# An adaLN block with fp32-split matmuls: where stores, code loads and stage loads stand in the queues

## The chip, the cores and the metric

The kernel runs on one core of a Trainium2 chip. The metric is the device time of one execution in microseconds (us). Three runs of the kernel before took 1575.81, 1576.01 and 1576.27 us.

## The reference, cut to what matters

The input x has 4 batches of 512 rows of 1024 floats. A modulation of six rows per batch (silu(c) @ wmod) scales, shifts and gates two branches: a matmul with a block-masked weight ("attention"), and a gated feed-forward with hidden size 2752 whose weights are 4-bit codes, looked up in a table of 16 values and scaled per block of 64.

```python
h = _layernorm(x, axis=-1) * (1 + ca) + sa
x = x + ga * _L0_attn_ref(h, L0_attn_weight, L0_attn_mask)
h = _layernorm(x, axis=-1) * (1 + cb) + sb
x = x + gb * _L0_ffn_ref(h, L0_ffn_w1_q, ...)
# _L0_ffn_ref
w1, w2, w3 = dequant_nf4(w1_q, w1_scale), dequant_nf4(w2_q, w2_scale), dequant_nf4(w3_q, w3_scale)
h = jax.nn.silu(jnp.einsum('bsd,hd->bsh', x, w1)) * jnp.einsum('bsd,hd->bsh', x, w2)
return jnp.einsum('bsh,dh->bsd', h, w3)
```

## The kernel before, in words

**Arithmetic.** Every float operand is split into a high half (rounded to the matmul's format) and a low half (the rest), and each product is three matmuls: high by high, low by high, high by low. ScalarE or VectorE copies the high half, VectorE subtracts to get the low one. In the feed-forward most products go by Strassen's scheme: seven products m1 to m7 of sums of blocks in place of eight. Block sums of the weights are made by VectorE, those of the input too (x_sum, x_low, L1750 and L1756, with the high halves by ScalarE, L1226).

**Codes.** The table of 16 values is a chain of eight piecewise-linear steps ("lines", L1030). One line is one pass of ScalarE over the two weight tiles of a chunk of 128 hidden units; chunk n is decoded by `lines(n, first, last)`, and the codes land in one of two buffers, n % 2 (w_codes, the same bytes as w_raw).

**Stages.** (1) The modulation, then 16 row tiles of 128 go through layer norm, transposition, modulation, the attention matmul, the residual and the second layer norm. (2) For batches 0 and 1 of the tile order (8 tiles, e = 0 to 7) the second norm's output is transposed (`turn2`) and modulated (`input2`, tile buffer modulated 1, HM[1]) at once; the modulated tile is also stored to xm_d. (3) Chunks 0 to 2 are plain: twelve groups of 24 matmuls (L2208 to L2210). (4) Pass 0 of the up-projection takes chunks 3 to 20 in steps g = 0, 1, ... of seven products each (L2219 to L2221), three "open" (m1, m2, m5), two "middle" (m4, m3), two "close" (m7, m6), and then a tail of 64 units. It also transposes and modulates the other eight tiles (e = 8 to 15), one in every second chunk. (5) Pass 1 takes all 21 chunks and the tail for the other half of the rows, with weights reloaded from t_d, while ScalarE decodes the down-projection's weights. (6) The down projection, seven products of 8 tiles.

**What sets the order.** There is no scheduler: each engine's program is written out by hand, and each waits by semaphores. Around the change:
- SP issues nearly all DMAs in one queue, in its written order. `load_codes(n, w)` (L574) loads the codes of a chunk, `store_sum` (L714) and `store_part` (L708) store block sums and blocks of the weights, `load_stage` (L669) loads 1 MB of the modulated input back for the x sums, `store_weight` (L720) stores pass 0's sums, `load_weight_up` (L726) loads pass 1's, `store_h_up` (L739) stores a product h. A wait in one of them holds up everything behind it.
- ScalarE issues the stores of tiles e = 0 to 7 itself (L1122), between modulation and the high half.
- VectorE's `sums(n)` (L1418) makes five sums in four buffers, so the fifth waits until the first is stored. `combine` (L1387) scales a decoded chunk, `finish` adds its halves.
- ScalarE's `copy_up` (L1240) takes m2 and m4 of a step out of PSUM; TensorE's m4 waits for the copy of m2, its m7 for that of m4. Step g's two products h are h(g, 1), left in up_left_then_c, and h(g, 0), left in up_gate.
- TensorE's `up_product` waits for the low half of the weight, in a pass's first step for the low half of x too, and for the first m1 also for the plain chunks' product h.

## Time and profile before

| what | value |
|---|---|
| median of three runs | 1576.01 us (1575.81 to 1576.27) |
| the profiled execution | 1576.27 us, span 1574.5 us |
| TensorE busy (PE) | 1508.0 us, 96% |
| VectorE busy (DVE) | 1130.9 us, 72% |
| ScalarE busy (ACT) | 942.6 us, 60% |
| mean granted clock of TensorE | 0.984 |
| DMA | 362.78 MB, mean 230 GB/s |
| chain that ended last | PE 79%, DMA 9%, DVE 5%, ACT 3% |

The span is what the profiler saw of the execution; the run's own time is 1.8 us longer. "Busy" counts the time an engine executes; matmuls overlap, so a busy TensorE is not one at its peak. The chain that ended last runs back from the last instruction, at each step to what released it. A time in a row is counted from the start of the span.

### The profile page before, as it was taken

The numbers are of one execution on the slowest core, as the hardware profiler recorded it, in microseconds if no ns is written. First come the engines' busy times: TensorE is split into PE (matmuls) and PEld (weight loads), VectorE is DVE, ScalarE is ACT, GpSimd is POOL, SyncE is SP. The second block draws the span as 40 slices with busy tenths as digits, with TensorE's granted clock in tenths as the row PEclk, the third lists the DMA queues.
The fourth block names the chain that finished last, engine by engine and source line by source line (L and its number), as shares of the span: only waits on it lengthen the run. The fifth ranks groups of instructions, "written<-read, shape, count | busy, mean of one in ns | idle before, by whom it ended". The sixth has DMA issues, their size and how long they took to land.

```text
span 1574.5 us, 19233 instructions
## 1 busy us (share of the span) xinstructions
PE 1508.0 (96%) x6984; PEld 1237.6 (79%) x6984; DVE 1130.9 (72%) x1750; ACT 942.6 (60%) x1089; POOL 5.5 (0%) x10
## 2 busy tenths in 40 slices
PE   4999998798999999998999999999989999999999
PEld 3688887677888888886887787887878888888887
DVE  5687785698888888859655565655675757956994
ACT  3475676799999999833876687873243432333220
POOL 0000000000000000000000000000000000000000
PEclk9999999799999999999999999999999999999999
DMA  9976434666666666554467767676676958947973
GB/s 366 371 255 229 147 121 146 248 208 208 224 222 212 208 207 194 179 200 147 161 202 239 241 205 237 210 239 235 217 270 231 368 200 297 345 160 270 397 277 124
DMA packets 188191, 362.78 MB, mean 230 GB/s; under 512 B 15392, under 2 KB 82368, under 8 KB 187072
## 3 DMA queue, kind: packets, MB, share of 16 engines
q1 hardware_dynamic: 179648, 357.35, 66.0%
q10 hardware_dynamic: 8448, 4.20, 0.9%
q8 instruction: 56, 0.92, 0.2%
q14 instruction: 39, 0.32, 0.1%
HBM read 258.16 MB, written 103.32 MB: 230 GB/s over the span
## 4 chain that ended last, share of the span: by engine, by line
PE 79%; DMA 9%; DVE 5%; ACT 3%; issue 2%; SPq 1%; ACTq 0%; DVEq 0%
PE ps L2219 13%; PE ps L2221 13%; PE ps L2220 13%; PE ps L2293 9%; PE ps L2292 9%; PE ps L2294 9%; PE ps L2125 3%; PE ps L2126 3%; PE ps L2127 3%; DMA wmod<-wmod 2%; DMA w_scale<-w3s 2%; DMA up_weight_raw<-t_d 2%; PE ps L2080 2%; PE ps L2063 1%; ACT modulated L1075 1%
## 5 line engine op out<-in xcount | busy, mean ns | idle before, releaser
L2219 PE MATMUL ps<-x_m_hi,up_weight_hi 128*128 128x512 f32 x972 | 381.8, 393 | 21.1 <-ACT up_left_then_c L1240 11.6
L2220 PE MATMUL ps<-x_m_lo,up_weight_hi 128*128 128x512 f32 x972 | 379.8, 391 | 0.0
L2221 PE MATMUL ps<-x_m_hi,up_weight_lo 128*128 128x512 f32 x972 | 379.7, 391 | 0.0
L1030 ACT ACTIVATE w_raw<-w_raw 128x2048 f32<-128x2048 f32 (+1 forms) x147 | 275.6, 1875 | 3.5
L2292 PE MATMUL ps<-t_hi,s_hi 128*128 128x512 f32 x616 | 240.9, 391 | 4.8 <-DVE s_lo L1929 4.8
L2293 PE MATMUL ps<-t_lo,s_hi 128*128 128x512 f32 x616 | 240.6, 391 | 0.0
L2294 PE MATMUL ps<-t_hi,s_lo 128*128 128x512 f32 x616 | 240.4, 390 | 0.0
L2219 PEld LDWEIGHTS ps<-x_m_hi,up_weight_hi 128*128 128x128 f32 x972 | 183.6, 189 | 63.0 <-issue 20.2
L1332 ACT ACTIVATE s_hi<-s_raw 128x1408 fp32r<-128x1408 f32 x56 | 77.4, 1382 | 240.4 <-DVE s_raw L1924 196.8
L2221 PEld LDWEIGHTS ps<-x_m_hi,up_weight_lo 128*128 128x128 f32 x972 | 183.5, 189 | 38.5
L2220 PEld LDWEIGHTS ps<-x_m_lo,up_weight_hi 128*128 128x128 f32 x972 | 183.7, 189 | 37.7
L1465 DVE TENSOR_TENSOR up_weight_lo<-up_weight_raw,up_weight_hi 128x512 fp32r<-128x512 f32 x241 | 155.9, 687 | 55.8 <-ACT up_weight_hi L1231 41.2
L1042 ACT ACTIVATE w_raw<-w_raw 128x1024 f32<-128x1024 f32 (+1 forms) x154 | 163.1, 1059 | 4.0
L2292 PEld LDWEIGHTS ps<-t_hi,s_hi 128*128 128x128 f32 x616 | 116.3, 189 | 30.0 <-DVE s_lo L1929 5.6
L2294 PEld LDWEIGHTS ps<-t_hi,s_lo 128*128 128x128 f32 x616 | 116.2, 189 | 24.1
L2293 PEld LDWEIGHTS ps<-t_lo,s_hi 128*128 128x128 f32 x616 | 116.2, 189 | 24.0
L1759 DVE TENSOR_TENSOR up_left_then_c<-ps,up_left_then_c 128x512 f32<-128x512 f32 x117 | 80.6, 689 | 44.0 <-PE ps L2221 36.9
L2125 PE MATMUL ps<-attn_w_hi,attn_in_hi 128*128 128x512 f32 x256 | 102.2, 399 | 0.6 <-DVE attn_in_lo L1557 0.3
L1455 DVE CAST up_weight_hi<-up_weight_raw 128x512 fp32r<-128x512 f32 x175 | 67.8, 422 | 48.4 <-DMA up_weight_raw<-t_d 48.2
L2127 PE MATMUL ps<-attn_w_hi,attn_in_lo 128*128 128x512 f32 x256 | 100.2, 391 | 0.0
L2126 PE MATMUL ps<-attn_w_lo,attn_in_hi 128*128 128x512 f32 x256 | 100.2, 391 | 0.0
L1929 DVE TENSOR_TENSOR s_lo<-s_raw,s_hi 128x1408 fp32r<-128x1408 f32 x56 | 90.7, 1620 | 4.7 <-ACT s_hi L1332 4.7
(147 smaller groups left out, 1968.5 us busy)
## 6 DMA issues: line engine op xcount, KB each, us to landing
s_raw<-h_d SPq DMA_DIRECT2D x96, 704.0 KB, 5.8
up_weight_raw<-t_d SPq DMA_DIRECT2D x150, 256.0 KB, 5.2
wmod<-wmod SPq DMA_DIRECT2D x12, 2048.0 KB, 15.4
t_d<-up_weight_raw SPq DMA_DIRECT2D x91, 256.0 KB, 2.9
t_raw<-w_d SPq DMA_DIRECT2D x88, 256.0 KB, 6.1
w_codes<-w12q SPq DMA_DIRECT2D x41, 512.0 KB, 4.7
w_d<-w_raw SPq DMA_DIRECT2D x22, 512.0 KB, 3.7
t_raw<-w_d SPq DMA_DIRECT2D x22, 512.0 KB, 8.9
```

Of the source, the lines that this page charges most:

```text
L1030: act.activation(RAW2[n % 2][:, cols], RAW2[n % 2][:, cols] if j else RQ2[n % 2][:, cols], ACT.Prelu, bias=bias, scale=sign, alpha=slope). ...
L1042: act.activation(E3[p][0:rows, :], (E3 if j else E3Q)[p][0:rows, :], ACT.Prelu, bias=bias, scale=sign, alpha=slope).then_inc(w3_line, 1)
L1465: dve.tensor_tensor(TT[i][1], src, TT[i][0].bitcast(F32), ALU.subtract).then_inc(t_ready, 1)
L2125: pe.matmul(acc, AH[par][:, c, :], WH[:, c, cols], start=(c == 0), stop=False)
L2126: pe.matmul(acc, AH[par][:, c, :], WL[:, c, cols], start=False, stop=False)
L2127: last = pe.matmul(acc, AL[par][:, c, :], WH[:, c, cols], start=False, stop=(c == C - 1))
L2219: pe.matmul(acc, th[:, k, :], xh[:, k, :], start=(first and k == 0), stop=False, skip_group_check=onto)
L2220: pe.matmul(acc, th[:, k, :], xl[:, k, :], start=False, stop=False, skip_group_check=onto)
L2221: last = pe.matmul(acc, tl[:, k, :], xh[:, k, :], start=False, stop=(stop and k == HALF_C - 1), skip_group_check=onto)
L2292: pe.matmul(acc, SH[p][:, k, :], TH[place(i)][k][:], start=(k == 0), stop=False)
L2293: pe.matmul(acc, SH[p][:, k, :], TL[place(i)][k][:], start=False, stop=False)
L2294: last = pe.matmul(acc, SL[p][:, k, :], TH[place(i)][k][:], start=False, stop=(k == HC - 1))
```

## The change

It moves work between queues and within them; no arithmetic is added or left out.

- The stores of modulated tiles 0 to 7 go from ScalarE's queue to SP's: tile t - 10 in the loop over the row tiles at t = 10 to 15, tiles 6 and 7 after it.
- Two of pass 0's four stage loads are issued after tile 6's store has landed, ahead of the part stores; the other two after tile 7's.
- The codes of chunk 3 are loaded after the sums of chunk 2 instead of those of chunk 1, those of chunk 4 after the plain chunks' loop.
- Tiles 8 to 15 are turned in chunks 4 to 11, one in each, instead of in every second chunk from 4 to 18.
- All four of pass 1's stage loads are issued behind the last weight stores and h stores of chunk 20, in place of three at the start of that chunk's part and one after it.
- h(g, 0) is left in and stored from up_c instead of up_gate: `copy_up` of m4 then waits for the store of the last h(g, 0), and VectorE's c11 for the last h only.
- ScalarE runs two lines of chunk 1 instead of four ahead of tile 7, the x halves m1, m4 and m3 ahead of all lines of chunk 3, and cuts chunk 4's lines elsewhere. At the end of pass 0 it does pass 1's open weights after x m4.
- VectorE makes h(0, 0) of the plain chunks ahead of chunk 1's weights, spreads the tail's weight halves over chunk 20, and at the end of pass 0 takes x m5 and x m4 ahead of the open weights.

```diff
@@ -461,7 +461,7 @@
     def turned_in(c):
-        return HALF_TILES + (c - LN2_AT) // 2 if LN2_AT <= c < LN2_AT + 2 * HALF_TILES and (c - LN2_AT) % 2 == 0 else None
+        return HALF_TILES + c - LN2_AT if LN2_AT <= c < LN2_AT + HALF_TILES else None
 
@@ -658,7 +658,8 @@
                 sp.wait_ge(modulated2, e + 1)
-                sp.wait_ge(half_modulated, e - SHARED_FROM + 1)
+                if e >= SHARED_FROM:
+                    sp.wait_ge(half_modulated, e - SHARED_FROM + 1)
                 for d in range(2):
@@ -670,6 +671,8 @@
                 k = t % TPB
+                if t >= 10:
+                    store_modulated(t - 10)
                 sp.wait_ge(x2_made, t + 1)
@@ -736,7 +739,7 @@
                 sp.wait_ge(h_made, made(g, b))
-                sp.dma_start(h_rows(c, 2 * pas + b), (UF + UG)[i][:].rearrange("p (t k) -> p t k", k=P)).then_inc(h_stored[i], 16)
+                sp.dma_start(h_rows(c, 2 * pas + b), (UF + [UC21])[i][:].rearrange("p (t k) -> p t k", k=P)).then_inc(h_stored[i], 16)
 
@@ -786,16 +789,21 @@
 
+            store_modulated(6)
             sp.wait_ge(gated, TILES)
...
                 load_codes(2, w)
+            sp.wait_ge(xm_stored[1], xm_stores(6))
+            for d in range(2):
+                load_stage(0, d, 0)
             for w in range(2):
                 store_part(0, w, w)
+            store_modulated(HALF_TILES - 1)
             sp.wait_ge(xm_stored[1], xm_stores(HALF_TILES - 1))
-            for d, b in ((0, 0), (1, 1), (1, 0), (0, 1)):
-                load_stage(0, d, b)
+            for d in (1, 0):
+                load_stage(0, d, 1)
             for name in SUM_NAMES:
@@ -804,8 +812,9 @@
                     store_sum(n, name)
-                load_codes(n + 2, 0)
-                load_codes(n + 2, 1)
+                if n == 2:
+                    load_codes(3, 0)
+                    load_codes(3, 1)
                 for b in range(2):
@@ -832,25 +841,14 @@
 
+            load_codes(4, 1)
+            load_codes(4, 0)
             for d in range(2):
...
             codes_after(PLAIN)
-            def pure_stores(n, w):
-                return 16 * sum(2 if k == FULL else 1 for k in range(2 - n % 2, n + 1, 2) if w == 0 or k < FULL)
-
             for c in range(PLAIN, FULL):
                 g = step_of(0, c)
-                if c == FULL - 1:
-                    for i in range(2):
-                        sp.wait_ge(xm_stored[i], xm_stores(TILES - 2 + i))
-                    for b in (1, 0):
-                        load_stage(1, b, 1)
-                    sp.wait_ge(sum_made, UP_SUMS.index((g, "m6")) + 1)
-                    sp.wait_ge(t_ready, READY.index((g, "m3")) + 1)
-                    for w in range(2):
-                        sp.wait_ge(pure_stored[w], pure_stores(FULL - 1, w))
-                    load_stage(1, 1, 0)
                 weights_io(step_of(0, c + 1), c + 1)
@@ -858,23 +856,25 @@
                 codes_after(c + 1)
-                if c < FULL - 1 and has_previous(g):
+                if has_previous(g):
                     for b in (1, 0):
...
 
-            gl, tail, first = LAST_STEP[0], TAILS[0], step_of(1, 0)
-            sp.wait_ge(t_ready, READY.index((tail, "m2")) + 1)
-            for w in range(2):
-                sp.wait_ge(pure_stored[2 + w], pure_stores(FULL, w))
-            load_stage(1, 0, 0)
+            for i in range(2):
+                sp.wait_ge(xm_stored[i], xm_stores(TILES - 2 + i))
+            for d, b in ((0, 1), (1, 1), (0, 0), (1, 0)):
+                if (d, b) == (0, 0):
+                    sp.wait_ge(sum_made, len(UP_SUMS))
+                    sp.wait_ge(t_ready, READY.index((TAILS[0], "m2")) + 1)
+                    for i in range(4):
+                        sp.wait_ge(pure_stored[i], 16 * len(range(2 - i // 2, FULL + (1 if i == 2 else 0), 2)) + (16 if i == 2 else 0))
+                load_stage(1, d, b)
             for i in range(NSLOT):
                 sp.wait_ge(t_moved[i], 16 * sum(weight_pass(k) == 0 and needs_sum(*WEIGHTS[k]) for k in range(i, len(WEIGHTS), NSLOT)))
-            for name in OPEN:
+            first = step_of(1, 0)
+            for name in OPEN + MIDDLE + CLOSE:
                 load_weight_up(first, name)
-            for b in (1, 0):
-                store_h_up(gl - 1, b)
-            for name in MIDDLE + CLOSE:
-                load_weight_up(first, name)
+            gl, tail = LAST_STEP[0], TAILS[0]
             store_h_up(tail, 0)
@@ -1117,10 +1117,6 @@
                         act.wait_ge(half_modulated, e - SHARED_FROM + 1)
-                    for d in range(2):
-                        row = (2 * b + d) * P
-                        act.dma_start(xm_d[row:row + P, :].rearrange("p (c t) -> p c t", c=HALF_C)[:, :, cols],
-                                      HM[1][:, HALF_C * d:HALF_C * (d + 1), :]).then_inc(xm_stored[1], 16)
                     act.activation(HH[:, b, :, cols], HM[1][:], ACT.Copy).then_inc(high2, 1)
@@ -1199,7 +1195,7 @@
             root(1, TILES - 1)
-            lines(1, 0, 4)
+            lines(1, 0, 2)
             input2(HALF_TILES - 1)
@@ -1231,17 +1227,14 @@
             def copy_up(g, name):
-                dst = UF[g % 2] if name == "m2" else UC21
+                dst, key = (UF[g % 2], (g, 1)) if name == "m2" else (UC21, (g, 0))
                 act.wait_ge(up_m_done, up_done(g, name))
-                if name == "m2":
-                    act.wait_ge(h_stored[h_buffer((g, 1))], stored_before(g, 1))
-                elif g:
-                    act.wait_ge(h_made, made(g - 1, 0))
+                act.wait_ge(h_stored[h_buffer(key)], stored_before(*key))
                 act.activation(dst[:], ps[:, up_bank(g, name), :], ACT.Copy).then_inc(up_copied, 1)
...
                 if g < 0:
-                    dst = (UF + UG)[h_buffer((g, b))]
+                    dst = (UF + [UC21])[h_buffer((g, b))]
                     act.wait_ge(up_m_done, up_done(g, 2 * b + 1))
@@ -1256,24 +1249,23 @@
 
-            lines(1, 4)
+            lines(1, 2)
             silu(0, 0)
...
             silu(1, 0)
-            lines(3, 0, 3)
             for name in ("m1", "m4", "m3"):
...
             silu(1, 1)
-            lines(3, 3)
+            lines(3)
             silu(2, 0)
-            lines(4, 0, 4)
+            lines(4, 0, 3)
             silu(2, 1)
-            lines(4, 4, 6)
+            lines(4, 3, 5)
             x_high(0, "m7")
             x_high(0, "m6")
-            lines(4, 6)
+            lines(4, 5)
             for c in range(PLAIN, FULL):
@@ -1294,13 +1286,13 @@
             x_high(1, "m1")
+            silu_up(tail, 0)
             x_high(1, "m2")
-            silu_up(tail, 0)
-            for name in OPEN:
-                weight_high_up(step_of(1, 0), name)
             silu_up(g, 0)
...
             x_high(1, "m4")
+            for name in OPEN:
+                weight_high_up(step_of(1, 0), name)
             silu_up(tail, 1)
@@ -1775,7 +1767,7 @@
                 if g:
-                    dve.wait_ge(h_stored[2], stored_before(g, 0))
+                    dve.wait_ge(h_made, made(g - 1, 0))
                 else:
@@ -1788,7 +1780,7 @@
                 if g < 0:
-                    dst = (UF + UG)[h_buffer((g, b))]
+                    dst = (UF + [UC21])[h_buffer((g, b))]
                     dve.wait_ge(h_stored[h_buffer((g, b))], stored_before(g, b))
@@ -1797,12 +1789,12 @@
                     dve.wait_ge(up_copied, 2 * g + 2)
-                    dve.tensor_tensor(UG[0][:], UG[0][:], UC21[:], ALU.mult).then_inc(h_made, 1)
+                    dve.tensor_tensor(UC21[:], UG[0][:], UC21[:], ALU.mult).then_inc(h_made, 1)
 
             sums(0)
+            make_h(0, 0)
             finish(1, 0)
             finish(1, 1)
-            make_h(0, 0)
             sums(1)
@@ -1834,9 +1826,6 @@
                     weight_sum(nxt, "m2")
-                    split_up(nxt, ("m4",))
-                    split_up(nxt, ("m3",))
-                    split_up(nxt, ("m2",))
                 else:
@@ -1849,16 +1838,13 @@
                     finish_c11(g - 1)
-                if n < FULL:
-                    split_up(nxt, ("m4",))
+                split_up(nxt, ("m4",))
                 if has_previous(g):
                     finish_c22(g - 1)
-                if n < FULL:
-                    split_up(nxt, ("m3",))
+                split_up(nxt, ("m3",))
                 if has_previous(g):
                     make_h_up(g - 1, 1)
-                if n < FULL:
-                    split_up(nxt, CLOSE)
+                split_up(nxt, ("m2",) if n == FULL else CLOSE)
                 if has_previous(g):
@@ -1868,14 +1854,14 @@
             make_h_up(tail, 0)
-            x_sum(1, "m4")
             finish_c22(gl)
...
             make_h_up(gl, 0)
+            x_low(1, "m5")
+            x_sum(1, "m4")
             split_up(first, OPEN)
-            x_low(1, "m5")
+            make_h_up(tail, 1)
             x_low(1, "m4")
-            make_h_up(tail, 1)
             x_sum(1, "m3")
```

**SP, in the plain chunks.** Before, from the last two sum stores of chunk 1 on: w_codes_79 are the codes of chunk 3, combined the block sums, h_tile a plain chunk's h, w_raw_80 chunk 2.

```order
L714 DMA t_d<-combined_92 128x512
L714 DMA t_d<-combined_93 128x512
L574 DMA w_codes_79<-w12q 128x1024 x2
L733 DMA h_d<-h_tile_88 128x4x128
L733 DMA h_d<-h_tile_89 128x4x128
L708 DMA t_d<-w_raw_80 128x512
L580 DMA w_scale_84<-w12s 128x1x128
L708 DMA t_d<-w_raw_80 128x512
```

After the change, from the h stores behind the sums of chunk 1 on:

```order
L736 DMA h_d<-h_tile_88 128x4x128
L736 DMA h_d<-h_tile_89 128x4x128
L711 DMA t_d<-w_raw_80 128x512
L580 DMA w_scale_84<-w12s 128x1x128
L711 DMA t_d<-w_raw_80 128x512
L580 DMA w_scale_85<-w12s 128x1x128
L717 DMA t_d<-combined_94 128x512
L717 DMA t_d<-combined_95 128x512
L717 DMA t_d<-combined_92 128x512
L717 DMA t_d<-combined_93 128x512
L717 DMA t_d<-combined_94 128x512
L574 DMA w_codes_79<-w12q 128x1024 x2
```

The codes of chunk 3 have moved behind chunk 2's part stores, scale loads and five sum stores.

**SP, at the end of pass 0.** Before, from the stores of chunk 18's h on: ffn_in_raw_db is a 1 MB stage (half d, batch b), w_raw_81 the tail's weights, t_d where pass 1's weights lie.

```order
L739 DMA h_d<-up_left_then_c_1_162 128x4x128
L739 DMA h_d<-up_gate_164 128x4x128
L669 DMA ffn_in_raw_11_160<-xm_d 128x2048
L669 DMA ffn_in_raw_01_159<-xm_d 128x2048
L669 DMA ffn_in_raw_10_158<-xm_d 128x2048
L708 DMA t_d<-w_raw_81 128x512 x2
L720 DMA t_d<-up_weight_raw 128x512
L669 DMA ffn_in_raw_00_157<-xm_d 128x2048
L726 DMA up_weight_raw<-t_d 128x512 x3
L739 DMA h_d<-up_left_then_c_0_161 128x4x128
L739 DMA h_d<-up_gate_164 128x4x128
```

After the change:

```order
L742 DMA h_d<-up_left_then_c_1_162 128x4x128
L742 DMA h_d<-up_c_163 128x4x128
L711 DMA t_d<-w_raw_81 128x512 x2
L723 DMA t_d<-up_weight_raw 128x512
L742 DMA h_d<-up_left_then_c_0_161 128x4x128
L742 DMA h_d<-up_c_163 128x4x128
L670 DMA ffn_in_raw_01_159<-xm_d 128x2048
L670 DMA ffn_in_raw_11_160<-xm_d 128x2048
L670 DMA ffn_in_raw_00_157<-xm_d 128x2048
L670 DMA ffn_in_raw_10_158<-xm_d 128x2048
L729 DMA up_weight_raw<-t_d 128x512 x7
```

Three stage loads have moved from before the tail's stores to behind them and behind chunk 19's h stores; the fourth moved with them.

**VectorE, at the start of pass 1.** Before, from the first x sum on: x_m_raw is an x sum, x_m_lo a low half, up_weight_lo (x3) the low halves of pass 1's open weights.

```order
L1750 TENSOR_TENSOR x_m_raw<-ffn_in_raw_00_157,ffn_in_raw_11_160 128x2048
L1756 TENSOR_TENSOR x_m_lo<-x_m_raw,x_m_hi 128x2048
L1756 TENSOR_TENSOR x_m_lo<-ffn_in_raw_00_157,x_m_hi 128x2048
L1759 TENSOR_TENSOR up_gate_164<-ps,up_left_then_c_1_162 128x512
L1793 MEMSET up_left_then_c_0_161 64x512
L1794 TENSOR_TENSOR up_left_then_c_0_161<-up_left_then_c_0_161,ps 64x512
L1750 TENSOR_TENSOR x_m_raw<-ffn_in_raw_10_158,ffn_in_raw_00_157 128x2048
L1759 TENSOR_TENSOR up_left_then_c_1_162<-ps,up_left_then_c_1_162 128x512
L1797 TENSOR_TENSOR up_left_then_c_1_162<-up_gate_165,up_left_then_c_1_162 128x512
L1800 TENSOR_TENSOR up_gate_164<-up_gate_164,up_c_163 128x512
L1465 TENSOR_TENSOR up_weight_lo<-up_weight_raw,up_weight_hi 128x512 x3
L1756 TENSOR_TENSOR x_m_lo<-ffn_in_raw_11_160,x_m_hi 128x2048
```

After the change:

```order
L1742 TENSOR_TENSOR x_m_raw<-ffn_in_raw_00_157,ffn_in_raw_11_160 128x2048
L1748 TENSOR_TENSOR x_m_lo<-x_m_raw,x_m_hi 128x2048
L1748 TENSOR_TENSOR x_m_lo<-ffn_in_raw_00_157,x_m_hi 128x2048
L1751 TENSOR_TENSOR up_gate_164<-ps,up_left_then_c_1_162 128x512
L1785 MEMSET up_left_then_c_0_161 64x512
L1786 TENSOR_TENSOR up_left_then_c_0_161<-up_left_then_c_0_161,ps 64x512
L1751 TENSOR_TENSOR up_left_then_c_1_162<-ps,up_left_then_c_1_162 128x512
L1789 TENSOR_TENSOR up_left_then_c_1_162<-up_gate_165,up_left_then_c_1_162 128x512
L1792 TENSOR_TENSOR up_c_163<-up_gate_164,up_c_163 128x512
L1748 TENSOR_TENSOR x_m_lo<-ffn_in_raw_11_160,x_m_hi 128x2048
L1742 TENSOR_TENSOR x_m_raw<-ffn_in_raw_10_158,ffn_in_raw_00_157 128x2048
L1457 TENSOR_TENSOR up_weight_lo<-up_weight_raw,up_weight_hi 128x512 x3
```

The low half from stage 11 (x m5) now stands ahead of the open weights, and so does the second x sum, whose high half ScalarE now makes ahead of the weights' high halves.

## Rows read from the trace of the kernel before

**Rows 1.** who TensorE (PE) waited for: us in all, times, longest, over the whole span.

```profile
PE ps L2219 <- ACT up_left_then_c L1240: 11.6, 3, 6.2
PE ps L2208 <- DVE w_lo L1398: 6.8, 1, 6.8
```

**Rows 2.** timeline of PE: start, us, line, out<-in; [idle before, releaser].

```profile
297.57 0.76 PE L2208 MATMUL ps<-ffn_in_hi,w_hi 128*128 128x512 f32 x1 [6.82 <-DVE w_lo L1398]
...
343.89 0.39 PE L2219 MATMUL ps<-x_m_hi,up_weight_hi 128*128 128x512 f32 x1
...
358.41 0.77 PE L2219 MATMUL ps<-x_m_hi,up_weight_hi 128*128 128x512 f32 x1 [6.20 <-ACT up_left_then_c L1240]
...
714.12 0.50 PE L2219 MATMUL ps<-x_m_hi,up_weight_hi 128*128 128x512 f32 x1 [0.63 <-DVE up_weight_lo L1465]
...
727.41 0.77 PE L2219 MATMUL ps<-x_m_hi,up_weight_hi 128*128 128x512 f32 x1 [4.83 <-ACT up_left_then_c L1240]
...
737.99 0.50 PE L2219 MATMUL ps<-x_m_hi,up_weight_hi 128*128 128x512 f32 x1 [2.07 <-DVE up_weight_lo L1465]
```

**Rows 3.** windows: length, busy (x instructions) of PE, PEld, DVE, ACT, POOL, granted clock, DMA.

```profile
276.72:283.10 6.38, 6.38 (x15) 5.00 (x16) 4.71 (x6) 6.27 (x5) 0.00 (x0) 0.52 0.61 209
343.90:352.20 8.30, 8.30 (x37) 6.56 (x35) 8.02 (x10) 8.00 (x5) 0.00 (x0) 1.00 0.76 232
```

**Rows 4.** timeline of ScalarE (ACT), first transition.

```profile
310.86 1.92 ACT L1030 ACTIVATE w_raw<-w_codes 128x2048 f32<-128x2048 int32 x1 [4.25 <-DMA w_codes<-w12q]
...
344.47 3.70 ACT L1226 ACTIVATE x_m_hi<-ffn_in_raw 128x2048 fp32r<-128x2048 f32 x2
...
357.69 0.58 ACT L1240 ACTIVATE up_left_then_c<-ps 128x512 f32<-128x512 f32 x1
```

**Rows 5.** timeline of VectorE (DVE), first transition.

```profile
293.61 0.69 DVE L1418 TENSOR_TENSOR combined<-w_raw_first,w_raw_first 128x512 f32<-128x512 f32 x1 [12.14 <-DMA t_d<-combined]
...
305.02 6.69 DVE L1750 TENSOR_TENSOR x_m_raw<-ffn_in_raw,ffn_in_raw 128x2048 f32<-128x2048 f32 x3
...
333.82 2.35 DVE L1387 SCALAR_TENSOR_TENSOR w_raw<-w_raw,w_scale 128x1024 f32<-128x1024 f32 x2
```

**Rows 6.** timeline of the SyncE queue (SPq): DMA issues, first transition.

```profile
279.33 2.29 SPq L669 DMA_DIRECT2D ffn_in_raw<-xm_d  x4
...
304.96 0.88 SPq L574 DMA_DIRECT2D w_codes<-w12q  x2
...
326.56 0.89 SPq L574 DMA_DIRECT2D w_codes<-w12q  x2
```

**Rows 7.** timelines of ACT, then DVE, in one chunk of pass 0.

```profile
560.05 0.60 ACT L1240 ACTIVATE up_c<-ps 128x512 f32<-128x512 f32 x1 [0.27 <-DVE up_gate L1800]
...
566.00 0.60 ACT L1240 ACTIVATE up_left_then_c<-ps 128x512 f32<-128x512 f32 x1 [1.08 <-PE ps L2221]
...
580.01 0.60 ACT L1240 ACTIVATE up_c<-ps 128x512 f32<-128x512 f32 x1
...
559.87 2.35 DVE L1387 SCALAR_TENSOR_TENSOR w_raw<-w_raw,w_scale 128x1024 f32<-128x1024 f32 x2
...
566.00 0.69 DVE L1437 TENSOR_TENSOR up_weight_raw<-w_raw 128x512 f32<-128x512 f32 x1 [1.18 <-PE ps L2221]
...
579.23 0.68 DVE L1800 TENSOR_TENSOR up_gate<-up_gate,up_c 128x512 f32<-128x512 f32 x1
```

**Rows 8.** tile up_gate stored from SP in 575 to 582 us (one store).

```profile
DMA to landing us min/median/max: 4.6/4.6/4.6
```

**Rows 9.** tile ffn_in_raw from SP, 677.4 to 679 us (three loads).

```profile
DMA to landing us min/median/max: 5.4/7.3/10.7
```

**Rows 10.** timeline of DVE, second transition.

```profile
692.77 0.69 DVE L1465 TENSOR_TENSOR up_weight_lo<-up_weight_raw,up_weight_hi 128x512 fp32r<-128x512 f32 x1 [11.42 <-DMA t_d<-up_weight_raw]
...
698.36 2.29 DVE L1750 TENSOR_TENSOR x_m_raw<-ffn_in_raw,ffn_in_raw 128x2048 f32<-128x2048 f32 x1 [0.71 <-DMA ffn_in_raw<-xm_d]
...
704.90 2.28 DVE L1756 TENSOR_TENSOR x_m_lo<-ffn_in_raw,x_m_hi 128x2048 fp32r<-128x2048 f32 x1
```

## The prediction

> **What bounds the kernel now.** I read the page first: TensorE is busy 96% of the 1574.5 us span, ScalarE 60%, VectorE 72%. So time is won or lost only where TensorE stands still, or runs slowly after it stood. The list of who TensorE waited for shows few such places [rows 1], and its timeline shows where they lie [rows 2]: 6.82 us at 297.57 (the low half of chunk 1's weights), 6.20 us at 358.41 (ScalarE's copy of m2 out of PSUM), 4.83 us at 727.41 (the same copy in pass 1) and 2.07 us at 737.99. They are in two transitions, attention to feed-forward (260 to 360) and pass 0 to pass 1 (690 to 740), and the change works on both. After a stop of this length the granted clock is 0.52, the lower of the two levels, 1.2 GHz: 15 matmuls take 6.38 us, where 37 take 8.30 at 1.00 [rows 3]. So such a stop costs some 14 x (0.425 - 0.224) = 2.8 us more.
>
> Then I read, engine by engine, who is late in a transition. In the first, ScalarE decodes weights: eight passes ("lines") of 1.92 us over a chunk's two weight tiles [rows 4]. It stood 4.25 us for the codes of chunk 3, loaded at 304.96, and from then on it is nearly continuously busy until the copy at 357.69 that TensorE waits for. ScalarE's decoding is the end of the first transition; VectorE's and the queue's times count as far as they hold it up.
>
> **The first transition, before chunk 3.** The change takes the stores of modulated tiles off ScalarE and puts them in SP's queue, loads two of the four input stages earlier, and runs two lines instead of four ahead of the last tile. VectorE's fifth sum of chunk 0 waited 12.14 us, to 293.61, for a store [rows 5] that SP had issued behind four 1 MB stage loads [rows 6]. Now two loads stand ahead of it. One load is about 3 us (three took 5.4, 7.3 and 10.7 us to land [rows 9]), so 6 us less. Against it, the last tile's store now waits in SP behind the two early loads and the two part stores, where ScalarE had issued it at once, and both the sums and the last loads wait for its landing: I take 3 us more. Net the fifth sum is 3 us earlier, about 290.5. A product h (0.6 us) now goes ahead of chunk 1's weights, so TensorE's stop ends at 295.1 instead of 297.57. Bounds: 6 us earlier (no cost of the store) to 3 later (the loads gain nothing).
>
> By the rule of the Trainium skill (DMA: Bandwidth & Descriptors, Queues, rings and completion order) each DMA engine takes turns between the queue rows it has work for, so ScalarE's own row did not stand behind SP's loads and SP's does. That speaks for the loss of 3 us and against the move; no row here times such a store behind loads.
>
> **The codes of chunk 3: the first large term.** They were loaded at 304.96, before the sums of chunk 2. Now they stand behind chunk 2's five sum stores, where chunk 4's codes stood, at 326.56 [rows 6]. Chunk 2's sums cannot move forward much, as VectorE works without a pause through x sums (6.69 us for the first three [rows 5]) and chunk 2's weights. With the 3 us gained the load goes out at 323.5. From issue to ScalarE's first line it took 310.86 - 304.96 = 5.9 us, so decoding of chunk 3 starts at 329.4 and ends after 8 x 1.92 = 15.4 us at 344.8. In the trace VectorE takes up chunk 3 at 333.82 [rows 5] and TensorE gets the first product at 343.89, 10.1 us later; now that is 344.8 + 10.1 = 354.9. TensorE arrives at 295.1 + (343.89 - 297.57) = 341.4, so it stops for 13.5 us where it had not stopped.
> ScalarE goes on from 344.8: a silu (0.5), chunk 4's lines (15.4), a silu (0.5), two x halves (3.7 [rows 4]), two lines of chunk 5 (3.8), the copy (0.6): 369.3, and TensorE follows at 369.4. It was 358.41. The lost time is 11.0 us; the stop for this copy stays (it is about 4 us), so the slow clock after it stays too. The extra slow stretch at 354.9 is hidden in front of the copy. Bounds from those of the fifth sum: 8 to 17 us.
>
> **Steady chunks.** The eight later tiles are turned in chunks 4 to 11 one after another, no longer in every second chunk. The transposes, eight tiles of modulation on ScalarE and VectorE and the loads are the same in number: 0. But h for half 0 is now stored from the buffer up_c, which ScalarE's next copy writes. That copy waited for VectorE's h only (0.27 us, at 560.05); now it waits until the store has landed, 4.6 us after issue with the codes ahead of it [rows 8]. The loop is: VectorE from the scaling at 559.87 to h at 579.91, 20.0 us less 2.3 of waits for TensorE (1.18 at 566.00 and two shorter); the store 4.7; ScalarE from copy to copy 19.96 less 1.08 of waiting [rows 7], 18.9. This goes round in two chunks: 41.3, so 20.6 us a chunk, against 19.96 of TensorE with a transpose. That is 0.7 us of lag in each of eight chunks, 5.3 in all. The cover is the time between the copy and TensorE's need of it, some 3.5 us when the loop starts. I take 1.6 us; the bounds are 0 (the lag fits in the cover) and 9 (a landing of 4.6 also in the chunks without a transpose). Queued behind that copy are a silu, the lines and the copy of m2.
>
> The Trainium skill (DMA: Bandwidth & Descriptors, Anatomy of one DMA) fits a DMA as about 2.0 us plus the bytes at 436 GB/s. For 256 KB that gives an estimate of 2.6 us, the loop would take 19.6 us a chunk, and the term would be 0; the row has 4.6 us, as the codes lie in front, and I go by the row.
>
> **The second transition: the second large term.** In the trace three of pass 1's stage loads went out from 677.4 on [rows 9], the last only when VectorE was past 693.4, and VectorE began x m1 at 698.36 [rows 10]. The early loads had a price, 11.42 us in which VectorE waited for the small store queued behind them. Now all four go out after the last h stores of the step before. Without the 11.42 us stall that h is ready at 695.4 (it needs TensorE's m6 of that step, which is eight products of 2.7 us before the end at 713.5, so about 691.5; VectorE then has a subtraction, a weight half pair, two products h and the tail's half pair, 0.4 to 0.7 us each), so the loads start at 695.8. The first sum needs the third load; of three loads in a row the third landed 10.7 us after its own issue, 11.7 after the first one's. So x m1 starts at 708, 9.6 us later. Bounds: 705 (all at the page's best rate, about 370 GB/s) and 712.
> From x m1's start to TensorE's m1 it was 714.12 - 698.36 = 15.8 us. The new order puts in this stretch, ahead of the weights' low halves, x m5's low half (2.2, by the 2.28 of 704.90), the high half of x m4 (1.9) and one weight half (0.6) that were done beside it: 20.5 us. TensorE starts pass 1 at 728.5, 14.4 us later. Three products take 8.2 + 2.8 us on the slow clock, to 739.4. Here something is given back: the copy (4.83 us of stop in the trace) is ready at 739.2 and its stop goes, so m4 starts 12.1 us later than in the trace. Then VectorE has the same chain as before (x m3, two x sums, close and open halves), and the next chunk's products start 12.4 us late, at 750.4 instead of 737.99, after a stop of 4.5 us which may bring the slow clock again: up to 2.8 more. I take 14. Bounds 9 to 19.
>
> **Sum.** The profiled execution took 1576.27 us, 0.26 above the median of 1576.01. 11.0 + 1.6 + 14 = 26.6, so 1602.9, or 1602.6 against the median: I say 1603. Pass 1 has slack on ScalarE, and the down projection is not changed.
>
> **The rivals.**
> 1. The store of h holds ScalarE in all steady chunks (upper bound, 9 instead of 1.6): 1576 + 11 + 9 + 14 = 1610. For it: the loop of 20.6 us; against it: chunks without a transpose give ScalarE 1.5 us less work (no modulation) and so a shorter loop.
> 2. Only the codes cost. The stage loads land early or TensorE's other waits give the time back: 1576 + 11 + 0 to 2 = 1588. For it: 11.42 us of stall go; against it: the stage loads are now issued 18 us later than the first three were.
> 3. Faster. The two VectorE stalls (12.14 and 11.42 us) and 16 DMA issues on ScalarE go, and the late loads are hidden. Then the first stop is 2.5 us shorter and the second transition's stops, 4.83 + 2.07 and 2.8 of slow clock, go: about 1564. It decides from where the codes of chunk 3 are issued by 310 (341.4 - 10.1 - 15.4 - 5.9); after the sums of chunk 2 that is 13 us out of reach.
>
> **How the numbers follow.** The forecast has 0.60, rival 1 0.17, rival 2 0.15, rival 3 0.03; 0.05 is left for other losses and for a wash. The range is 1588 to 1616: 26.6 with all lower bounds is 17 less a little (1593, and rival 2 at 1588), with the upper ones short of all at once 40. What differs by less than 0.2% (3 us) can't be told from no change here. Faster 0.04, same 0.02, slower 0.94.
>
> **What would show it.** Right: a TensorE stop of 10 to 16 us just before the first product of the up-projection, with the releaser VectorE's h; ScalarE waiting for codes until about 329; TensorE's m4 at about 369; at the end of pass 0 a stop of 10 to 18 us before pass 1's m1, with VectorE waiting for a stage load until about 720 in the new run's time. Wrong: chunk 3's lines begin before 320, or the second stop is under 5 us, or repeated stops for the copy of m2 in chunks 4 to 20 (rival 1).

## The result and the profile after

The changed kernel takes 1627.36 us (median of four runs, 1624.24 to 1628.27) against 1576.14 us of the kernel before on the same chip: a ratio of 1.032 [1.0303, 1.0338], 51 us slower. The forecast was 1603 in a range of 1588 to 1616. Both transitions came out near their terms; the steady chunks of pass 0, priced at 1.6 us, cost 26.7.

First the timeline of TensorE (PE) in the changed kernel, its longer stops and the last product of pass 0; columns are start, duration, engine, line, operation, and in brackets the stop just before with what ended it.

```profile
297.29 0.77 PE L2194 MATMUL ps<-ffn_in_hi,w_hi 128*128 128x512 f32 x1 [13.11 <-DVE w_lo L1390]
...
356.34 0.77 PE L2205 MATMUL ps<-x_m_hi,up_weight_hi 128*128 128x512 f32 x1 [13.17 <-DVE h_tile L1730]
...
370.80 0.76 PE L2205 MATMUL ps<-x_m_hi,up_weight_hi 128*128 128x512 f32 x1 [4.40 <-ACT up_left_then_c L1233]
...
430.49 0.47 PE L2205 MATMUL ps<-x_m_hi,up_weight_hi 128*128 128x512 f32 x1 [2.14 <-ACT up_c L1233]
...
453.65 0.47 PE L2205 MATMUL ps<-x_m_hi,up_weight_hi 128*128 128x512 f32 x1 [1.34 <-ACT up_c L1233]
...
478.40 0.77 PE L2205 MATMUL ps<-x_m_hi,up_weight_hi 128*128 128x512 f32 x1 [4.54 <-ACT up_c L1233]
...
501.52 0.47 PE L2205 MATMUL ps<-x_m_hi,up_weight_hi 128*128 128x512 f32 x1 [0.90 <-ACT up_c L1233]
...
526.00 0.47 PE L2205 MATMUL ps<-x_m_hi,up_weight_hi 128*128 128x512 f32 x1 [4.32 <-ACT up_c L1233]
...
571.20 0.56 PE L2205 MATMUL ps<-x_m_hi,up_weight_hi 128*128 128x512 f32 x1 [3.95 <-ACT up_c L1233]
...
752.19 0.39 PE L2207 MATMUL ps<-x_m_hi,up_weight_lo 128*128 128x512 f32 x1
...
767.07 0.79 PE L2205 MATMUL ps<-x_m_hi,up_weight_hi 128*128 128x512 f32 x1 [14.49 <-DVE up_weight_lo L1457]
...
788.88 0.50 PE L2205 MATMUL ps<-x_m_hi,up_weight_hi 128*128 128x512 f32 x1 [3.83 <-DVE up_weight_lo L1457]
```

Three marks on this timeline divide the loss: the first product m4 behind the copy stop in chunk 3, the last product of pass 0, and the products of the next chunk of pass 1. Before, they stood at 358.41, 713.10 and 737.99 [rows 2] (713.10 is the start of the last product of pass 0); after, at 370.80, 752.19 and 788.88. So the first transition lost 12.4 us, the rest of pass 0 (354.69 to 381.39) 26.7, and the second transition (24.89 to 36.69) 11.8. That is 50.9; pass 1 and the down projection add 4.4 more in the two profiled executions (1631.59 - 1576.27 = 55.3).

Who TensorE waited for, over the whole span of the changed kernel (us in all, times, longest). The wait for mask_column lies at the kernel's start and is nearly the same in both; behind it, the list of the kernel before was led by ScalarE's copy of m2 with 11.6 us [rows 1], and no copy into up_c stood in it. The first line is of the kernel before, the others of the changed one:

```profile
PE ps L2150 <- DVE mask_column L1638: 16.0, 1, 16.0
...
PE ps L2205 <- DVE up_weight_lo L1457: 18.3, 2, 14.5
PE ps L2205 <- ACT up_c L1233: 17.2, 6, 4.5
PE ps L2136 <- DVE mask_column L1630: 16.4, 1, 16.4
PE ps L2205 <- DVE h_tile L1730: 13.2, 1, 13.2
PE ps L2194 <- DVE w_lo L1390: 13.1, 1, 13.1
```

And four windows of 80 us of pass 0 (window, its length, busy us and instructions of TensorE, of its weight loads, of VectorE, ScalarE and GpSimd, the granted clock, the DMA share, GB/s), and behind them the second window in the kernel before:

```profile
380.00:460.00 80.00, 76.52 (x346) 63.40 (x345) 62.31 (x110) 64.97 (x56) 0.00 (x0) 0.98 0.62 205
460.00:540.00 80.00, 70.24 (x305) 57.77 (x304) 59.73 (x109) 63.37 (x57) 0.00 (x0) 0.94 0.54 177
540.00:620.00 80.00, 75.96 (x331) 62.44 (x330) 61.28 (x105) 68.99 (x53) 0.00 (x0) 0.98 0.59 187
620.00:700.00 80.00, 80.00 (x354) 66.24 (x354) 67.83 (x116) 71.25 (x50) 0.00 (x0) 1.00 0.59 188
...
460.00:540.00 80.00, 80.00 (x363) 66.51 (x362) 69.27 (x121) 74.61 (x59) 0.00 (x0) 1.00 0.67 214
```

The first three lose 17.3 us of busy time and, at 0.98, 0.94 and 0.98 of the clock, by estimate another (0.02 + 0.06 + 0.02) x 80 = 8.0: 25.3 of the 26.7 us. The fourth, behind the last turned tile, loses nothing. Both engines that feed TensorE are busy less than 90% there: this is a loop of waits, not an engine that is full.

**The loop.** One round of it on ScalarE (ACT), VectorE (DVE), SP's queue, and ScalarE again:

```profile
452.91 0.60 ACT L1233 ACTIVATE up_c<-ps 128x512 f32<-128x512 f32 x1 [4.38 <-DMA h_d<-up_c]
...
457.66 0.58 ACT L1233 ACTIVATE up_left_then_c<-ps 128x512 f32<-128x512 f32 x1
...
477.66 0.60 ACT L1233 ACTIVATE up_c<-ps 128x512 f32<-128x512 f32 x1 [5.95 <-DMA h_d<-up_c]
...
458.35 1.49 DVE L1751 TENSOR_TENSOR up_left_then_c<-ps,up_left_then_c 128x512 f32<-128x512 f32 x2 [1.11 <-ACT up_left_then_c L1233]
...
466.82 0.68 DVE L1792 TENSOR_TENSOR up_c<-up_gate,up_c 128x512 f32<-128x512 f32 x1
...
467.41 0.96 SPq L574 DMA_DIRECT2D w_codes<-w12q  x2
468.43 0.43 SPq L742 DMA_DIRECT2D h_d<-up_left_then_c  x1
468.90 1.22 SPq L742 DMA_DIRECT2D h_d<-up_c  x1
```

ScalarE copies m4 into up_c at 452.91 and, a silu and two lines later, m2 at 457.66. VectorE waits for that second copy (1.11 us), works nine microseconds without a pause to h at 467.5, SP issues the store behind 1 MB of codes at 468.90, and it lands just before 477.66, when ScalarE, idle for 5.95 us, may copy the next m4. One chunk is one round: 4.75 + 9.8 + 1.4 + 8.8 = 24.75 us, against 19.96 of TensorE. This is the longest; the seven rounds from 405.48 to 570.46, each with a turned tile, took 21.9 to 24.75 us, 23.6 in the mean. The whole span shows the same wait in its list of groups (busy us, mean ns, idle before and its releaser), first in the changed kernel, then in the one before:

```profile
L1233 ACT ACTIVATE up_c<-ps 128x512 f32<-128x512 f32 x39 | 23.3, 598 | 131.2 <-DMA h_d<-up_c 131.2
...
L1240 ACT ACTIVATE up_c<-ps 128x512 f32<-128x512 f32 x39 | 22.8, 585 | 17.2 <-DVE up_gate L1800 17.2
```

Before, this copy waited for VectorE's h only, 0.27 us in the chunk of [rows 7].

### The profile page after: what moved, and what is told of

It is laid out like the page before. It is cut to its first block, busy times and chain, and to the rows that moved or that the text cites. A ratio compares the mean times of both kernels' runs of the same rounds, so it can differ in the third digit from the quotient of the medians.

```text
span 1629.8 us, 19234 instructions
## 1 busy us (share of the span) xinstructions
PE 1516.3 (93%) x6984; PEld 1242.1 (76%) x6984; DVE 1128.8 (69%) x1750; ACT 938.8 (58%) x1089; POOL 5.5 (0%) x10
## 4 chain that ended last, share of the span: by engine, by line
PE 39%; DMA 7%; DVE 4%; issue 2%; ACT 1%; SPq 1%; DVEq 0%; ACTq 0%
PE ps L2278 8%; PE ps L2279 8%; PE ps L2280 8%; PE ps L2205 5%; PE ps L2206 5%; PE ps L2207 5%; DMA h_d<-up_c 2%; DMA w_scale<-w3s 2%; DMA up_weight_raw<-t_d 2%; DMA w_d<-w_raw 1%; DVE up_weight_lo L1457 1%; DVE up_left_then_c L1751 1%; DVE w_raw L1873 1%; DMA ffn_in_raw<-xm_d 1%; DVE x_m_raw L1742 1%
## 5 line engine op out<-in xcount | busy, mean ns | idle before, releaser
L2205 PE MATMUL ps<-x_m_hi,up_weight_hi 128*128 128x512 f32 x972 | 387.2, 398 | 62.2 <-DVE up_weight_lo L1457 18.3
L2206 PE MATMUL ps<-x_m_lo,up_weight_hi 128*128 128x512 f32 x972 | 385.2, 396 | 0.0
L2207 PE MATMUL ps<-x_m_hi,up_weight_lo 128*128 128x512 f32 x972 | 384.6, 396 | 0.0
L1447 DVE CAST up_weight_hi<-up_weight_raw 128x512 fp32r<-128x512 f32 x175 | 67.6, 421 | 48.7 <-DMA up_weight_raw<-t_d 48.7
L1233 ACT ACTIVATE up_c<-ps 128x512 f32<-128x512 f32 x39 | 23.3, 598 | 131.2 <-DMA h_d<-up_c 131.2
```

The lines of the kernel that those rows point to most:

```text
L2205: pe.matmul(acc, th[:, k, :], xh[:, k, :], start=(first and k == 0), stop=False, skip_group_check=onto)
L2206: pe.matmul(acc, th[:, k, :], xl[:, k, :], start=False, stop=False, skip_group_check=onto)
L2207: last = pe.matmul(acc, tl[:, k, :], xh[:, k, :], start=False, stop=(stop and k == HALF_C - 1), skip_group_check=onto)
```

## The experiments

Every kernel is read by the same three marks on TensorE's timeline, in its profiled execution; ratios are against the kernel before on the same chip, and differences between kernels of two chips are taken from the ratios, times 1576. "m4" is the start of m4 behind the copy stop, "pass 0" the time from there to the last product of pass 0, "second" from there to the next chunk's products in pass 1.

| kernel | median us | ratio [95%] | m4 | pass 0 | second |
|---|---|---|---|---|---|
| before | 1576.14 | | 358.41 | 354.7 | 24.9 |
| after | 1627.36 | 1.032 [1.0303, 1.0338] | 370.80 | 381.4 | 36.7 |
| e1 h in up_gate | 1602.93 | 1.016 [1.0145, 1.0175] | 370.73 | 356.1 | 36.3 |
| e2 before, h in up_c | 1589.71 | 1.0072 [1.0055, 1.0089] | 358.59 | 365.3 | 26.7 |
| e3 tiles alternate | 1609.90 | 1.0205 [1.019, 1.022] | 371.25 | 362.4 | 36.2 |
| e4 before, tiles each chunk | 1578.58 | 1.0001 [0.9992, 1.0011] | 356.70 | 356.8 | 24.9 |
| e5 codes early | 1616.15 | 1.0236 [1.0216, 1.0257] | 362.62 | 377.1 | 36.1 |
| e6 e1 and e5 | 1594.91 | 1.0099 [1.0084, 1.0115] | 363.64 | 356.4 | 36.1 |
| e7 before, codes late | 1596.28 | 1.0108 [1.009, 1.0126] | 376.31 | 355.9 | 24.9 |
| e8 h ahead of the codes | 1615.21 | 1.0233 [1.0218, 1.0248] | 371.26 | 367.8 | 36.3 |
| e9 before, stages late | 1584.18 | 1.0044 [1.003, 1.0058] | 357.85 | 355.4 | 31.7 |
| x1 four sums first | 1571.79 | 0.9952 [0.9935, 0.9968] | 354.06 | 354.6 | 24.7 |
| x4 five sums first | 1572.29 | 0.9961 [0.9946, 0.9977] | 351.66 | 356.6 | 24.9 |
| x5 x4, weights first | 1570.94 | 0.9945 [0.9926, 0.9965] | 351.70 | 354.8 | 23.2 |

### The store of h: e1 to e4

e1 is the changed kernel with h of half 0 in up_gate again, so that the copy of m4 waits for VectorE only:

```diff
-                dve.tensor_tensor(UC21[:], UG[0][:], UC21[:], ALU.mult).then_inc(h_made, 1)
+                dve.tensor_tensor(UG[0][:], UG[0][:], UC21[:], ALU.mult).then_inc(h_made, 1)
```

(with the store's source and the waits that go with either buffer).

> The changed kernel with h(g, 0) made in and stored from up_gate again, as before; all else as changed. Theory A (a loop of one chunk through the store of h: copy of m4, copy of m2, VectorE's work up to h(g, 0), its store's landing, the next copy of m4): TensorE's stops at m7 in pass 0 go, with their slow clock, 26 to 31 us less than the changed kernel's 1627, so 1596 to 1601. Theory B (the traffic and the extra work of turning a tile in every chunk): 1620 or more, the stops stay. Theory C (ScalarE has no lead because chunk 3's codes came late): 1620 or more.

It took some 25 us less than the change (1.032 less 1.016), nearly all in pass 0 (381.4 to 356.1), with tiles still turned in eight chunks in a row and the codes still late: the loop through the store is the missed term. What is left, 1602.93 and so just above the theory's 1601, is the two transitions.

e2 is the reverse: the kernel before with that one edit.

> The kernel before with h(g, 0) made in and stored from up_c, and nothing else changed: tiles turned in every second chunk, codes early. Theory A: the copy of m4 waits for the store in every chunk; the loop binds in chunks with a tile, so 5 to 15 us more than 1576. Theory B: within 3 us of 1576, as nothing is turned more often. Theory C: within 3 us of 1576, as the codes are early.

The edit alone costs 11.3 us (ratio 1.0072), and pass 0 grows by 10.6 (its profiled execution, 1595.22 us, was the longest of the four, so the marks of this row are on the high side). ScalarE waits for the store there too; over 380 to 700:

```profile
ACT up_c L1237 <- DMA h_d<-up_c: 37.2, 11, 5.0
```

So less than half of the 26.7 us comes from the buffer by itself. e3 and e4 ask for the rest: e3 is the changed kernel with tiles turned in every second chunk as before, e4 the kernel before with tiles turned in eight chunks in a row.

```diff
-        return HALF_TILES + c - LN2_AT if LN2_AT <= c < LN2_AT + HALF_TILES else None
+        return HALF_TILES + (c - LN2_AT) // 2 if LN2_AT <= c < LN2_AT + 2 * HALF_TILES and (c - LN2_AT) % 2 == 0 else None
```

> The changed kernel with tiles 8 to 15 turned in every second chunk, as before; h still in up_c and codes still late. Theory A: half of the chunks lose the tile's 1.4 us and its 1 MB of traffic ahead of the store, so some 10 to 18 us less than 1627. Theory B: all 27 us go, 1600. Theory C: 1625 to 1630, unchanged.

> The kernel before with tiles 8 to 15 turned in chunks 4 to 11, one each; h in up_gate. Theory A: within 3 us of 1576. Theory B: 1595 or more. Theory C: within 3 us of 1576.

Turning in a row costs nothing where h leaves from up_gate (e4, 1.0001), and 18 us (1.032 less 1.0205) where it leaves from up_c (after 381.4, e3 362.4 in pass 0). In e3 TensorE stops for the copy in every second chunk only, from 446.78 on: five stops of 0.6 to 1.6 us, 40 us apart. ScalarE's copies of m4 in e3 show why:

```profile
527.18 0.60 ACT L1233 ACTIVATE up_c<-ps 128x512 f32<-128x512 f32 x1 [4.72 <-DMA h_d<-up_c]
...
544.77 0.60 ACT L1233 ACTIVATE up_c<-ps 128x512 f32<-128x512 f32 x1 [0.33 <-DMA h_d<-up_c]
...
568.03 0.60 ACT L1233 ACTIVATE up_c<-ps 128x512 f32<-128x512 f32 x1 [4.46 <-DMA h_d<-up_c]
```

The round with a tile takes 23.3 us (544.77 to 568.03), nearly as long as in the changed kernel; the one without takes 17.6 and gives the lag back. Two chunks together take 40.1 to 40.9 us between 405.90 and 608.52, against 39.0 of TensorE (521.05 to 560.05, copy to copy, in the kernel before). With a tile in each chunk nothing gives the lag back: there, two chunks took 46.4 to 47.9 us between 405.48 and 547.18. The two edits are cheap one by one (0 and 11 us) and cost 25 together (the changed kernel less e1, which turns in a row too).

### The landing of the store: e8

The changed kernel with SP issuing h ahead of the next codes:

```diff
-                codes_after(c + 1)
                 if has_previous(g):
                     for b in (1, 0):
                         store_h_up(g - 1, b)
+                codes_after(c + 1)
```

> The changed kernel, but SP issues the two stores of h in the chunks of pass 0 ahead of the next codes, not behind them. h is still in up_c. Theory (the loop copy of m4, copy of m2, VectorE's nine microseconds to h, issue behind the codes, landing 5.3 to 8.7 us behind their traffic, is what costs 26 us): issue and landing fall to 0.5 + 2.9 to 4, the loop to some 18 to 19.5 us, below TensorE's 19.96; ScalarE's waits for the store fall from 49 to under 25 us, the stops of TensorE for the copy into up_c go, and the time is 1601 to 1608. Rival 1 (the place in the queue does not matter, the landing is long because all sixteen DMA engines are loaded): landing stays over 5, time 1620 to 1628. Rival 2 (the codes, now issued only when h is made, come late for ScalarE's decoding): ScalarE waits over 3 us a chunk for the codes, time over 1615 with stops of TensorE for weights.

It gained 14 us (1.032 less 1.0233), 13.6 of them in pass 0: between the theory and its rivals, and neither holds alone. The median of the landing fell from 7.1 to 4.0 us between 380 and 600, and ScalarE's wait for the store, between 380 and 700, from 48.7 to 11.1 us; but the codes, now behind h, came late, and ScalarE waited 25.9 us for them there, 1.7 a chunk. A round of e8, on SP and ScalarE:

```profile
464.10 0.54 SPq L742 DMA_DIRECT2D h_d<-up_left_then_c  x1
464.68 0.62 SPq L742 DMA_DIRECT2D h_d<-up_c  x1
465.41 2.34 SPq L574 DMA_DIRECT2D w_codes<-w12q  x2
...
470.95 0.60 ACT L1233 ACTIVATE up_c<-ps 128x512 f32<-128x512 f32 x1 [2.49 <-DMA h_d<-up_c]
471.44 0.59 ACT L1247 ACTIVATE up_gate<-ps 128x512 f32<-128x512 f32 x1
474.52 1.91 ACT L1030 ACTIVATE w_raw<-w_codes 128x2048 f32<-128x2048 int32 x1 [2.48 <-DMA w_codes<-w12q]
```

The wait for h is 2.49 us where it had been 5.95, and ScalarE now waits 2.48 us for the codes. Moving the store gave back about half of the loss, net of this new wait; what the place behind the codes costs by itself this run does not separate.

### The codes: e5, e6, e7

e5 is the changed kernel with the codes of chunks 3 and 4 loaded ahead of the sums, as before; e6 is e1 and e5 together; e7 the kernel before with only this move.

```diff
-                if n == 2:
-                    load_codes(3, 0)
-                    load_codes(3, 1)
+                load_codes(n + 2, 0)
+                load_codes(n + 2, 1)
...
-            load_codes(4, 1)
-            load_codes(4, 0)
```

> The changed kernel with one part undone: the codes of chunks 3 and 4 are loaded before the sums of chunks 1 and 2 again. Theory (the late codes set the end of the first transition, and are worth 11 to 12 us there, independent of what follows): ScalarE no longer waits 9.67 us for the codes at 331, TensorE's stop of 13.17 us in front of chunk 3 shrinks to under 2 us, m4 starts at about 359, and the time falls by 11 to 12 us to about 1616. Rival (the loop through the store of h takes back what TensorE gains, since ScalarE and VectorE enter the steady chunks with less lead): TensorE's stops for ScalarE's copy into up_c grow from 17 to over 22 us and the time falls by under 6 us, to 1621 or more.

> The changed kernel with two parts undone: h of half 0 in up_gate again and the codes of chunks 3 and 4 early. What is left of the change is the second transition, the stores of modulated tiles in SP's queue, the order of lines and the turning of tiles in eight chunks in a row. Theory (three separate losses, of 12, 26 and 12 us): 1603 less 12, about 1591, with the only long stop, of 14 us, in front of pass 1's first product. Rival (the parts are not additive, a loss is held by another): 1600 or more, if something else stands where the codes stood, or 1580 or less, if the second transition's loss came from the lost lead.

> The kernel before with one part of the change: the codes of chunks 3 and 4 are loaded behind the sums of the next chunk. Theory (this move is the first transition's loss by itself): ScalarE waits for the codes of chunk 3 until about 332, TensorE stops some 13 us in front of chunk 3, m4 starts near 372, and the steady chunks give nothing back: 1576 to 1578 plus 11 to 14, so 1588 to 1592. Rival (with the old loop, whose store ends nothing, the steady chunks of pass 0 have slack on every engine but TensorE, which cannot catch up: the same; but if the loss came partly from the stores of modulated tiles in SP's queue) under 8 us, below 1586.

e5 took 13 us less than the change (1.032 less 1.0236) and e6 10 less than e1, near the theory's 12. TensorE's stop in front of chunk 3 went from 13.17 to 3.48 us, not under 2, and m4 from 370.8 to 362.6, not 359: 4.2 us of the first transition's loss are not the codes. 1.3 of them are there at chunk 1's first product already (298.84 against 297.57 before). The others come with ScalarE's new order, as its timeline in e5 shows:

```profile
317.05 3.73 ACT L1219 ACTIVATE x_m_hi<-x_m_raw 128x2048 fp32r<-128x2048 f32 x2 [9.90 <-DVE ffn_in_raw L1739]
...
322.95 1.92 ACT L1027 ACTIVATE w_raw<-w_codes 128x2048 f32<-128x2048 int32 x1
```

The codes went out at 305.64, nearly as in the kernel before (304.96), but the x halves now stand ahead of chunk 3's lines, and ScalarE waits 9.90 us for VectorE's x sums before it comes to the codes: decoding starts at 322.95, before at 310.86 [rows 4]. In e5 the loop took nothing back; the stops for the copy fell to 14.4 us, and pass 0 was 4.3 us shorter, not longer. So the lost lead did not hide behind the loop, and the parts add up nearly.

e7 was the surprise, 17 us (ratio 1.0108) instead of 11 to 14. ScalarE in e7:

```profile
330.97 1.92 ACT L1033 ACTIVATE w_raw<-w_codes 128x2048 f32<-128x2048 int32 x1 [26.27 <-DMA w_codes<-w12q]
332.93 3.87 ACT L1033 ACTIVATE w_raw<-w_raw 128x2048 f32<-128x2048 f32 x2
336.69 5.49 ACT L1229 ACTIVATE x_m_hi<-x_m_raw 128x2048 fp32r<-128x2048 f32 x3
```

In the old order the x halves (5.49 us) stand behind chunk 3's first lines, so they waited with them for 26 us. The changed kernel puts them ahead of the lines and waits 9.76 us for the x sums and then 9.67 for the codes. It reaches m4 376.31 - 370.80 = 5.5 us earlier than e7. The order on ScalarE is the likely reason, though other edits of the first transition stand between the two kernels and no run has the order alone. So the same order costs where the codes are early (e5) and seems to help where they are late.

### The stage loads of pass 1: e9

The kernel before, with SP's order of the changed kernel at the end of pass 0 and both engines' orders of before:

```diff
-                if c == FULL - 1:
-                    ...
-                    for b in (1, 0):
-                        load_stage(1, b, 1)
...
+            for d, b in ((0, 1), (1, 1), (0, 0), (1, 0)):
+                ...
+                load_stage(1, d, b)
```

> The kernel before with one part of the change: pass 1's four stage loads stand in SP's queue behind the last stores of h of pass 0, the weights of its first step in one row behind them; VectorE's and ScalarE's orders are those of before. Theory (the late loads are most of the second transition's 11.5 us): VectorE waits some 10 us for ffn_in_raw before x m1, TensorE stops 7 to 12 us in front of pass 1's first product (before: 0.6), and as VectorE has done the halves of m4, m3, m2 meanwhile only part of it comes back: 1584 to 1588. Rival (the order on VectorE and ScalarE, not the loads, makes the loss): under 4 us, below 1582.

7 us (ratio 1.0044), as the theory had it. VectorE and TensorE in e9:

```profile
705.33 2.29 DVE L1739 TENSOR_TENSOR x_m_raw<-ffn_in_raw,ffn_in_raw 128x2048 f32<-128x2048 f32 x1 [11.29 <-DMA ffn_in_raw<-xm_d]
...
721.09 0.79 PE L2208 MATMUL ps<-x_m_hi,up_weight_hi 128*128 128x512 f32 x1 [7.42 <-DVE up_weight_lo L1454]
```

VectorE's wait for the loads (11.29 us) replaces the one for the small store (11.42 before [rows 10]); x m1 starts 7.0 us later than before. The second transition is 6.8 us longer in e9 and 11.8 in the change. The other 5.0 us go to the order on VectorE and ScalarE, which the prediction had at 20.5 - 15.8 = 4.7: from x m1 to m1 it is 15.8 us in e9 (705.33 to 721.09), as before, and 20.7 in the changed kernel (746.38 to 767.07).

### A version that beats both: x1, x4, x5

The row on which the first term rested, VectorE waiting 12.14 us for a store queued behind four stage loads [rows 5, 6], can be treated by itself. x1 is the kernel before with four of the five sum stores ahead of the loads, x4 with all five, x5 is x4 with the last weights' stores ahead of pass 1's stage loads as well.

```diff
+            for name in SUM_NAMES[:4]:
+                store_sum(0, name)
             for d, b in ((0, 0), (1, 1), (1, 0), (0, 1)):
                 load_stage(0, d, b)
-            for name in SUM_NAMES:
-                store_sum(0, name)
+            store_sum(0, SUM_NAMES[4])
```

> The kernel before, and in SP's queue four of the five sum stores of chunk 0 stand ahead of the four 1 MB stage loads. Theory (VectorE's wait of 12.14 us at 293.61 is a store queued behind four loads, and TensorE's stop of 6.82 us at 297.57 hangs on it): VectorE's wait shrinks to under 4 us, the stop at 297.57 goes, chunk 1 starts some 6 us earlier, and with the slow clock that followed the stop 5 to 9 us are gained: 1567 to 1572. Rival (ScalarE's decoding is the end of the first transition, so an earlier start of chunk 1 only makes the stop at 358 longer): m4 still starts at 358 and the time is within 2 us of before. Rival 2: the stage loads land later and hold ScalarE's x halves; slower by 2 or more.

> The kernel before, with all five sum stores of chunk 0 ahead of the four stage loads. With four of them ahead the chip gave 7 us; VectorE's fourth sum of chunk 1 then still waited 6.2 us for the fifth store, which stood behind the loads, and the codes of chunk 3 wait for that sum. Theory: that wait goes, codes go out 5 us earlier, ScalarE's wait of 6.0 us for them shrinks, and 2 to 5 us more are gained than with four: 1567 to 1570. Rival (the stage loads, 1.6 us later behind the fifth store, which waits for its sum, hold VectorE's x sums instead): within 2 us of the kernel with four ahead, 1570 to 1574.

> As the one before, and before pass 1 the stores of chunk 20's weights stand ahead of the three stage loads in SP's queue. Theory (VectorE's wait of 11.42 us at 704.90 is for the small store queued behind three stage loads; without it ScalarE's copy of m2 and the halves of pass 1 come earlier): VectorE's wait is under 4 us, TensorE's stops of 4.8 and 2.1 us at the start of pass 1 shrink, 2 to 5 us less than the one before. Rival (the stage loads come 3 us later, and VectorE's x sums with them): the same time or up to 3 us more.

x1 is faster than the kernel before, 0.9952 [0.9935, 0.9968]. The wait at the fifth sum shrank from 12.14 to 0.30 us, the stop at 297.57 went, and another wait came a chunk later, in x1 at the fourth sum of chunk 1 and, against the theory, in x4 at the fifth (VectorE in x1, then in x4):

```profile
298.10 0.69 DVE L1419 TENSOR_TENSOR combined<-w_raw 128x512 f32<-128x512 f32 x1 [6.23 <-DMA t_d<-combined]
```

```profile
299.08 0.69 DVE L1418 TENSOR_TENSOR combined<-w_raw 128x512 f32<-128x512 f32 x1 [6.73 <-DMA t_d<-combined]
```

Four buffers hold the sums, so in x1 the fourth sum waits for chunk 0's fifth store, behind the loads. In x4 that one is out of the way, and the fifth sum waits for chunk 1's own first store, issued at 290.57, 8.5 us before, when the loads of 282.79 to 285 were still in flight (landing 8.0 in the median). Moving one store past the loads moves the wait to the next one: x1 and x4 can't be told apart (7.0 and 4.8 us less in the medians). In x5 VectorE's wait of 11.42 us in front of pass 1 (it ended at 692.77 [rows 10], not at 704.90 as the expectation has it) is gone and its profiled span is 1564.8, but its ratio, 0.9945 [0.9926, 0.9965], overlaps those of x1 and x4; that the third edit gains more is not shown.

## Why the prediction was wrong

**The steady chunks: the step that failed.** The term was 1.6 us, its upper bound 9, and it measured 26.7 (381.4 less 354.7); e1 takes all but 1.4 of it away. The mechanism was named, the wait of the copy for the store; what failed is the loop of two chunks, 41.3 us, that gave its size.
- The loop closes within one chunk. The prediction wrote that the copy of m2 is queued behind the copy of m4 on ScalarE, and did not go on to ask who waits for that copy. VectorE does (1.11 us at 458.35), and then makes the very h whose store the next copy of m4 needs. Closed so, the rows before the change would have given an estimate of 22.4 us a chunk: 4.9 from the copy of m4 to that of m2 (5.95 less a wait of 1.08), 12.8 from there to h (566.00 to 579.91 [rows 7], less two waits for TensorE, shown below) and 4.7 for the store. That is 2.4 over TensorE's 19.96, or 19 us in eight chunks. The changed kernel had 23.6 in the mean.
- A loop of two chunks is right where a chunk with a tile and one without take turns. There e3 measured 40.1 to 40.9 us, close to the 41.3. But the change puts eight chunks with a tile in a row, and two of them took 46.4 to 47.9. "Chunks without a transpose give ScalarE less work" was the argument against rival 1, and between 4 and 11 the changed kernel has no such chunks. The edit of the turned tiles was priced by its number of operations, 0, and alone it is 0 (e4). It was the recovery time of the other edit.
- The landing was taken from one row, 4.6 us [rows 8], where the store went out 3.4 us behind the codes. In the loop the two follow each other by 1.5 us, and five such stores took 7.1 to 8.7 us to land. Not all of this is added to the round, as the issue also came sooner after the copy of m2 (11.2 us, against 12.8 before).

```profile
572.36 0.69 DVE L1759 TENSOR_TENSOR up_gate<-ps,up_left_then_c 128x512 f32<-128x512 f32 x1 [0.18 <-PE ps L2221]
...
575.08 0.69 DVE L1759 TENSOR_TENSOR up_left_then_c<-ps,up_left_then_c 128x512 f32<-128x512 f32 x1 [0.97 <-PE ps L2221]
```

The term's cost was also counted without the clock: six stops of 0.9 to 4.5 us brought it to 0.94 in one window, by estimate 8.0 us in all.

The Trainium skill (DMA: Bandwidth & Descriptors, Anatomy of one DMA) has a fit, made on DMAs issued by GpSimd, by which such a store would take an estimated 2.6 us; these stores are issued by SP. The trace comes near it where the codes are far ahead: in the kernel before, the four stores issued 5.8 us behind the codes landed in 2.4 to 3.5 us. The prediction went by the row of 4.6, and in the loop that was too low as well.

**The first transition: right in size.** 11.0 forecast, 12.4 measured. The steps, forecast and measured: the fifth sum at 290.5 and 292.73, decoding of chunk 3 at 329.4 and 331.17, chunk 3's first product at 354.9 and 356.34 after 13.5 and 13.17 us of stop, m4 at 369.4 and 370.80.

```profile
283.53 0.69 DVE L1410 TENSOR_TENSOR combined<-w_raw_first 128x512 f32<-128x512 f32 x1 [8.31 <-DMA xm_d<-modulated]
...
292.73 0.69 DVE L1410 TENSOR_TENSOR combined<-w_raw_first,w_raw_first 128x512 f32<-128x512 f32 x1 [6.71 <-DMA t_d<-combined]
...
331.17 1.92 ACT L1030 ACTIVATE w_raw<-w_codes 128x2048 f32<-128x2048 int32 x1 [9.67 <-DMA w_codes<-w12q]
```

The step that was off is the lead at the fifth sum, 0.9 us instead of 3, and with it the end of TensorE's stop, 297.29 instead of 295.1: the wait for the store behind the loads halved (12.14 to 6.71), but VectorE now waited 8.31 us, until 283.53, for the last modulated tile's store. In SP's queue, behind two loads and two part stores, it took up to 7.2 us to land; issued by ScalarE before, up to 2.9, when the loads had not yet gone out. The prediction argued this step by the turn-taking between queues of the Trainium skill (DMA: Bandwidth & Descriptors, Queues, rings and completion order). Its direction came out; no run here has ScalarE issue that store with loads in flight, so the turn-taking itself is not shown.

**The second transition: right in size.** 14 forecast, 11.8 measured at the mark. x m1 followed the last product of pass 0 by 746.38 - 752.19 = -5.8 us, before by 698.36 - 713.10 = -14.7: 8.9 later, forecast 9.6; m1 then 20.7 us behind it, forecast 20.5. TensorE stopped 14.49 us. From m1 to the next chunk's products it was 21.8 us, forecast 21.9: the stop for the copy of m2 went, and the next stop was 3.83 instead of 4.5 us. The difference in the sum is 0.5 at m1 and the 1.6 us put on top for a slow clock. Those came too, but lie behind the mark: after the stop of 3.83 us eight matmuls started 0.43 us apart instead of 0.23 (the window below), which is 8 x 0.2 = 1.6 us.

```profile
746.38 2.29 DVE L1742 TENSOR_TENSOR x_m_raw<-ffn_in_raw,ffn_in_raw 128x2048 f32<-128x2048 f32 x1 [11.50 <-DMA ffn_in_raw<-xm_d]
```

```profile
789.90:793.40 3.50, 3.50 (x10) 2.70 (x9) 3.50 (x3) 0.00 (x0) 0.00 (x0) 0.51 0.95 351
```

**The rivals.** Rival 1 was the right mechanism, at 0.17 and with a price of 9 instead of 26.7: its price came from the same two-chunk loop, so its upper bound was no bound. Its sign named repeated stops for the copy of m2; they came for the other copy, that of m4. Rival 2, only the codes cost, falls with e1 and e9, and rival 3, faster, with the result. With all upper bounds at once the sum was 1621 (17 + 9 + 19), below the measured time too: the bound of one term was worked out from the same loop as the term.

What stays open: of the 4.4 us in pass 1 and behind it, 1.6 are the slow clock at 789.95 and 2.8 are not settled. ScalarE waits in pass 1 for the store of h too (48.3 us between 790 and 1100). From the last mark to the end of the profiled execution it was 838.3 us before, 842.7 in the change and 838.0 in e1, which speaks for that store; but e5 and e8, which have it too, took 839.2 and 838.2. The profiled execution of the changed kernel was also 3.3 us longer than the longest of the other four.

## What to carry to other kernels

When an edit makes an engine wait for a DMA's landing, follow the loop through every engine that waits for what is queued behind that instruction, until it returns to the store, and compare the round with the bound engine's pace in the heaviest chunk; a mean of two holds only where heavy and light chunks take turns. Price two edits together where one takes the light iterations in which the other recovers: here 0 and 11 us became 25. And take the landing from a place where the queue stands as it will, since the round itself pulls the issues together.

## What was not expected of the hardware

- A store of 256 KB landed in 2.4 to 3.5 us when it was issued 5.8 us behind 1 MB of codes (four stores, before), in 4.6 when 3.4 us behind [rows 8], and in 7.1 to 8.7 when 1.5 us behind (five stores, after). Its size was the same in all.
- Six stops of at most 4.5 us in a stretch of 150 us went with a granted clock of 0.94 in one window of 80 us and 0.98 in two: behind the stop of 4.54 us matmuls of 128x512 started 0.43 us apart instead of 0.23. By the estimate above, a third of the loss in the steady chunks is clock and not waiting.
